# Expert tiles in rounds of 4, 8 and 24, each drained by itself, and fill rows issued by ScalarE

**Trace summary.** The page is one execution under the profiler, slowest core; times in us unless marked ns, Lnnn a source line. Parts: engine busy times, 40 slices in busy tenths (PEclk is TensorE's granted clock), DMA queues, the critical chain, the costliest instruction groups (busy, mean ns, idle before and its releaser), DMA issues.

```text
span 133.6 us, 2528 instructions
## 1 busy us (share of the span) xinstructions
PE 80.5 (60%) x509; PEld 65.8 (49%) x509; DVE 84.4 (63%) x428; ACT 78.6 (59%) x276; POOL 72.3 (54%) x81
## 2 busy tenths in 40 slices
PE   6889989597699000299950899989498940000000
PEld 2438554383298000199950899979488830000000
DVE  0549989993999792021886058989889989910000
ACT  4076798795786385056760179999699971520000
POOL 4040027287777777787100006878787878777720
PEclk9999999999779975556998569999999995555555
DMA  4895781101111598867983757777763111111100
GB/s 123 243 351 156 203 269 45 49 21 58 47 63 42 127 256 242 177 128 213 110 97 102 172 133 208 195 189 236 190 188 87 36 36 48 44 39 56 39 17 0
DMA packets 17055, 16.81 MB, mean 126 GB/s; under 512 B 2796, under 2 KB 14334, under 8 KB 17040
## 3 DMA queue, kind: packets, MB, share of 16 engines
q1 hardware_dynamic: 14432, 11.86, 36.8%
q0 software_dynamic: 2176, 4.35, 9.7%
q10 hardware_dynamic: 432, 0.44, 1.1%
HBM read 11.24 MB, written 5.66 MB: 127 GB/s over the span
## 4 chain that ended last, share of the span: by engine, by line
SPq 23%; PE 14%; issue 13%; DMA 13%; DVE 12%; POOL 11%; ACT 7%; POOLq 1%; DVEq 0%
SPq L263 10%; SPq L258 7%; POOL rows_by_expert L602 6%; POOL out_dram L606 5%; DMA rows_by_expert<-blank 5%; SPq L221 4%; DMA rows_by_expert<-rows,slot 3%; PE token_banks L328 3%; PE gate_banks L313 3%; DMA router_w<-router_w_dram 3%; DMA xg<-rows_by_expert 2%; PE token_banks L334 2%; SPq L280 2%; PE gate_banks L310 2%; ACT rows L472 2%
## 5 line engine op out<-in xcount | busy, mean ns | idle before, releaser
L606 POOL DMA_INDIRECT out_dram<-y,xg x36 | 36.3, 1009 | 27.3 <-ACT y L513 19.4
L602 POOL DMA_INDIRECT rows_by_expert<-rows,slot x32 | 32.6, 1020 | 23.3 <-DVE slot L759 11.2
L513 ACT ACTIVATE y<-y,nmr,rstd 128x128 f32<-128x128 f32 x36 | 15.5, 486 | 5.6 <-DVE nmr L856 5.6
L359 PE MATMUL gate_banks<-cf,xg 128*128 128x128 f32 x18 | 4.4, 336 | 17.4 <-DMA xg<-rows_by_expert 17.4
L864 DVE SCALAR_TENSOR_TENSOR y<-y,score,xg 128x128 f32<-128x128 f32 x36 | 11.7, 348 | 0.3
L506 ACT ACTIVATE hgT<-token_banks,b 128x128 f32<-128x128 f32 x36 | 10.2, 373 | 2.6 <-PE token_banks L370 2.6
L385 PE MATMUL gate_banks<-w,hgT 128*128 x72 | 11.2, 306 | 0.3 <-ACT hgT L506 0.2
L359 PEld LDWEIGHTS gate_banks<-cf,xg 128*128 128x128 f32 x18 | 2.4, 165 | 18.3 <-DMA xg<-rows_by_expert 9.2
L861 DVE TENSOR_TENSOR y<-gate_banks,b 128x128 f32<-128x128 f32 x18 | 5.5, 317 | 9.3 <-PE gate_banks L385 9.3
L370 PE MATMUL token_banks<-xgT,w1x 128*128 128x128 f32 x72 | 11.2, 307 | 0.0
L313 PE MATMUL gate_banks<-xT,gate_w 128*128 128x512 f32 x16 | 9.2, 658 | 3.2 <-ACT keep L465 3.2
(11 more groups left out here) (125 smaller groups left out, 190.0 us busy)
## 6 DMA issues: line engine op xcount, KB each, us to landing
w1x<-w_dram SPq DMA_DIRECT2D x36, 128.0 KB, 2.9
xg<-rows_by_expert SPq DMA_DIRECT2D x36, 68.5 KB, 2.3
xT<-xT_dram SPq DMA_DIRECT2D x7, 256.0 KB, 6.2
out_dram<-y,xg POOLq DMA_INDIRECT x36
rows_by_expert<-blank SPq DMA_DIRECT2D x8, 68.5 KB
b<-b_dram SPq DMA_DIRECT2D x1, 512.0 KB, 7.1
rows_by_expert<-rows,slot POOLq DMA_INDIRECT x32, 2.6
rows_by_expert<-blank SPq DMA_DIRECT2D x1, 479.5 KB, 8.5
```

The source lines that it names most:

```text
L513: nc.scalar.activation(y[:, i, :], y[:, i, :], ACT.Identity, bias=nmr2[:, i:i + 1], scale=rstd2[:, i:i + 1]).then_inc(y_done, 1)
L602: nc.gpsimd.indirect_dma_start(out=xs_dram, out_offset=bass.IndirectOffsetOnAxis(ap=slot[:, t:t + 1], axis=0), in_=rows[:, t, :], in_offse ...
L606: nc.gpsimd.indirect_dma_start(out=out_d, out_offset=bass.IndirectOffsetOnAxis(ap=token_of(i), axis=0), in_=y[:, i, :], in_offset=None, bo ...
```

**Old kernel.**

- time, median of 3 runs: 134.28 us (133.88 to 136.61)
- the profiled execution: 135.5 us, its span 133.6 us
- TensorE busy: 80.5 us (60%)
- VectorE busy: 84.4 us (63%)
- ScalarE busy: 78.6 us (59%)
- GpSimd busy: 72.3 us (54%)
- mean granted TensorE clock: 0.823 of full speed

**Computes.**

```python
k = x @ Wz.T + bz                                  # x: 8 batches x 512 tokens x 128
pre = x @ Wh.T + bh
# minGRU in logs; the same as h[t] = sigmoid(-k) * h[t-1] + sigmoid(k) * g(pre), h[-1] = 0.5
h = jnp.exp(log_x)[:, 1:]
x = _layernorm(x + h)
# top-1 mixture of 8 experts over the 4096 tokens
logits = (x @ w_red) @ (wg / norm(wg)).T
scores, idx = max(softmax(logits)), argmax(softmax(logits))
hid = gelu(x @ W1[idx] + b1[idx])                  # 128 -> 256
o = (hid @ W2[idx] + b2[idx]) * scores             # 256 -> 128
out = _layernorm(x + o)
```

**Modification.** Tiles are worked in three rounds of 4, 8 and 24, so there are three tables. The first is made with unit 1 (batches 1 and 2), placed after the scan of batch 5; the second with unit 2, the third with unit 3. The loops of TensorE, ScalarE and VectorE run round by round: within a round they are as before, at its end VectorE computes the deviation of the round's last tiles and ScalarE normalizes all that are left, before either begins the next round. The eight stores of fill rows move from SyncE's queue to ScalarE's, after the load of the Gelu table and ahead of the first copy of a transposed pair. On SyncE the store of the spare blank rows moves behind the loads of w2 and b2, and in the last round w1 of 12 tiles is issued before the rows are waited for.

```diff
--- before.py
+++ after.py
@@ -18,13 +18,14 @@
 
 UNITS = [[0], [1, 2], [3, 4], [5, 6, 7]]
 UNIT_OF = [u for u, batches in enumerate(UNITS) for _ in batches]
-TABLE_UNIT = [2, 3]
-DONE = [0, 12]
+TABLE_UNIT = [1, 2, 3]
+DONE = [0, 4, 12]
 LAST = len(DONE) - 1
 MAIN = 36
 REST = (N + E * (P - 1)) // P - MAIN
-LISTED = [12, MAIN + REST - 12]
+LISTED = [4, 8, MAIN + REST - 12]
 PAIRS = MAIN // 2
+ROUNDS = [(a // 2, b // 2) for a, b in zip(DONE, DONE[1:] + [MAIN])]
 QUADS = [(q, q + 2) for q in range(0, PAIRS - 2, 2)] + [(PAIRS - 2, PAIRS - 1), (PAIRS - 1, PAIRS)]
 
 
@@ -37,6 +38,9 @@
 
 
 WARM = 9
+
+
+AHEAD = 12
 
 
 
@@ -154,8 +158,8 @@
         tsum = sb("tsum", [P, max(LISTED)])
         toff = sb("toff", [P, max(LISTED)])
         tprod = sb("tprod", [P, max(LISTED), E])
-        texp = [sb(f"texp{r}", [P, LISTED[r]], i32) for r in range(2)]
-        trow = [sb(f"trow{r}", [P, LISTED[r]], i32) for r in range(2)]
+        texp = [sb(f"texp{r}", [P, LISTED[r]], i32) for r in range(len(DONE))]
+        trow = [sb(f"trow{r}", [P, LISTED[r]], i32) for r in range(len(DONE))]
         used_rows = sb("used_rows", [P, 1], i32)
 
         blank = sb("blank", [P, W])
@@ -199,7 +203,7 @@
         sgap_done, tanh_done, gate_done, score_done = (sem(n) for n in (
             "score_gap_done", "score_tanh_done", "score_gates_done", "score_done"))
         sc = sem("score_chain")
-        scattered = sems("rows_scattered_for_round", 2)
+        scattered = sems("rows_scattered_for_round", len(DONE))
         xg_done, w1_done = sems("expert_rows_loaded", PAIRS), sems("w1_of_pair_loaded", PAIRS)
         xT_done, xgT_done, up_done, gelu_done = sem("x_transposed"), sem("xgT_copied"), sem("up_done"), sem("gelu_done")
         down_done, o_read = sem("down_done"), sem("o_read")
@@ -244,13 +248,13 @@
             sp.dma_start(router_w[:, :], router_w_d).then_inc(ld_rt, 16)
             for s in range(1, B):
                 sp.dma_start(xT[:, tok(s)], xT_d[:, tok(s)]).then_inc(ld_x[s], 16)
-            sp.wait_ge(blank_ready, 1)
-            sp.dma_start(xs_dram[SPARE:ROWS, :].rearrange("(t p) c -> p t c", p=P),
-                         blank[:, :].unsqueeze(1).to_broadcast([P, SPARE_TILES, W])).then_inc(blank_stored, 16)
             sp.wait_ge(z_done, 2)
             sp.dma_start(b1[:, :], b1_d).then_inc(ld_b1, 16)
             sp.dma_start(w2[:, :, :, :], w2_d.rearrange("e (k p) c -> p e k c", p=P)).then_inc(ld_w2, 16)
             sp.dma_start(b2[:, :], b2_d.rearrange("e c -> (e c)").partition_broadcast(P)).then_inc(ld_b2, 16)
+            sp.wait_ge(blank_ready, 1)
+            sp.dma_start(xs_dram[SPARE:ROWS, :].rearrange("(t p) c -> p t c", p=P),
+                         blank[:, :].unsqueeze(1).to_broadcast([P, SPARE_TILES, W])).then_inc(blank_stored, 16)
 
             def load_w1(i):
                 e = experts_of(ENG.SP, i, 4)
@@ -266,26 +270,27 @@
                 return sum(TB * len(b) for u, b in enumerate(UNITS) if round_of_unit(u) == r)
 
             sp.wait_ge(table_done, 1)
-            for i in range(0, DONE[1], 4):
+            load_w1(0)
+            sp.wait_ge(scattered[0], 16 * scatters(0))
+            load_rows(0)
+            sp.wait_ge(table_done, 2)
+            load_w1(4)
+            load_w1(8)
+            sp.wait_ge(scattered[1], 16 * scatters(1))
+            load_rows(4)
+            load_rows(8)
+
+            sp.wait_ge(table_done, 3)
+            for i in range(DONE[LAST], DONE[LAST] + AHEAD, 4):
                 load_w1(i)
-            sp.wait_ge(scattered[0], 16 * scatters(0))
-            for i in range(0, DONE[1], 4):
+            sp.wait_ge(scattered[LAST], 16 * scatters(LAST))
+            sp.wait_ge(filled, 16 * E)
+            sp.wait_ge(blank_stored, 16)
+            load_rows(DONE[LAST])
+            for i in range(DONE[LAST] + 4, MAIN, 4):
                 load_rows(i)
-
-            sp.wait_ge(blank_stored, 16)
-            sp.wait_ge(fill_done, 1)
-            for e0 in range(0, E, 4):
-                at = load_values(ENG.SP, fill[0:1, e0:e0 + 4], SPARE - P, "an expert has at most N rows of its REG")
-                for i in range(4):
-                    sp.dma_start(xs_dram[bass.ds(at[i], P), :], blank[:, :]).then_inc(filled, 16)
-            sp.wait_ge(table_done, 2)
-            load_w1(DONE[1])
-            sp.wait_ge(scattered[1], 16 * scatters(1))
-            sp.wait_ge(filled, 16 * E)
-            for i in range(DONE[1], MAIN, 4):
-                load_rows(i)
-                if i + 4 < MAIN:
-                    load_w1(i + 4)
+                if i + AHEAD - 4 < MAIN:
+                    load_w1(i + AHEAD - 4)
 
             with sp.If(rest_used(ENG.SP, sp) > (MAIN - DONE[LAST]) * P):
                 e = experts_of(ENG.SP, MAIN, REST)
@@ -418,18 +423,19 @@
             x_part(7)
             h_part(7)
             rank(3)
-            x_transpose(0)
-            x_transpose(1)
-            up(0)
-            for q in range(PAIRS):
-                if q + 2 < PAIRS:
-                    x_transpose(q + 2)
-                if q + 1 < PAIRS:
-                    up(q + 1)
-                if q % 2 == 0:
-                    pe.wait_ge(table_done, round_of(2 * q) + 1)
-                    e = experts_of(ENG.PE, 2 * q, 4)
-                down(q, e[2 * (q % 2):2 * (q % 2) + 2])
+            for first, end in ROUNDS:
+                x_transpose(first)
+                x_transpose(first + 1)
+                up(first)
+                for q in range(first, end):
+                    if q + 2 < end:
+                        x_transpose(q + 2)
+                    if q + 1 < end:
+                        up(q + 1)
+                    if q % 2 == 0:
+                        pe.wait_ge(table_done, round_of(2 * q) + 1)
+                        e = experts_of(ENG.PE, 2 * q, 4)
+                    down(q, e[2 * (q % 2):2 * (q % 2) + 2])
 
             with pe.If(rest_used(ENG.PE, pe) > (MAIN - DONE[LAST]) * P):
                 e = experts_of(ENG.PE, MAIN, REST)
@@ -512,6 +518,15 @@
                 for i in (2 * q, 2 * q + 1):
                     nc.scalar.activation(y[:, i, :], y[:, i, :], ACT.Identity, bias=nmr2[:, i:i + 1],
                                          scale=rstd2[:, i:i + 1]).then_inc(y_done, 1)
+
+            def fill_up():
+
+                act.wait_ge(blank_ready, 1)
+                act.wait_ge(fill_done, 1)
+                for e0 in range(0, E, 4):
+                    at = load_values(ENG.Activation, fill[0:1, e0:e0 + 4], SPARE - P, "an expert has at most N rows of its REG")
+                    for i in range(4):
+                        act.dma_start(xs_dram[bass.ds(at[i], P), :], blank[:, :]).then_inc(filled, 16)
 
             act.dma_start(xT[:, tok(0)], xT_d[:, tok(0)]).then_inc(ld_x[0], 16)
             act.wait_ge(eps_ready, 2)
@@ -543,23 +558,25 @@
             normalize(6)
             normalize(7)
             nc.scalar.activation(warm_act[:, :], eps[:, :], ACT.Gelu)
+            fill_up()
             LAG = 5
-            copy_xT(0)
-            copy_xT(1)
-            quad_gates(0)
-            for q in range(PAIRS):
-                if q % 2 == 0:
-                    act.wait_ge(table_done, round_of(2 * q) + 1)
-                    e = experts_of(ENG.Activation, 2 * q, 4)
-                gelu(q, e[2 * (q % 2):2 * (q % 2) + 2])
-                if q + 2 < PAIRS:
-                    copy_xT(q + 2)
-                if q % 2 == 1 and q + 1 < PAIRS:
-                    quad_gates((q + 1) // 2)
-                if q >= LAG:
-                    normalize2(q - LAG)
-            for q in range(PAIRS - LAG, PAIRS):
-                normalize2(q)
+            for first, end in ROUNDS:
+                copy_xT(first)
+                copy_xT(first + 1)
+                quad_gates(first // 2)
+                for q in range(first, end):
+                    if q % 2 == 0:
+                        act.wait_ge(table_done, round_of(2 * q) + 1)
+                        e = experts_of(ENG.Activation, 2 * q, 4)
+                    gelu(q, e[2 * (q % 2):2 * (q % 2) + 2])
+                    if q + 2 < end:
+                        copy_xT(q + 2)
+                    if q % 2 == 1 and q + 1 < end:
+                        quad_gates((q + 1) // 2)
+                    if q >= first + LAG:
+                        normalize2(q - LAG)
+                for q in range(max(first, end - LAG), end):
+                    normalize2(q)
 
             with act.If(rest_used(ENG.Activation, act) > (MAIN - DONE[LAST]) * P):
                 e = experts_of(ENG.Activation, MAIN, REST)
@@ -953,6 +970,7 @@
             candidate(5)
             gated(5)
             scan(5)
+            table(0)
             route(2)
             candidate(6)
             gated(6)
@@ -961,20 +979,22 @@
             candidate(7)
             gated(7)
             scan(7)
-            table(0)
+            table(1)
             route(3)
             slots(3)
-            table(1)
```

(23 more changed lines are left out.)

**Outcome.** The edit cost 4.6% of the run time.

| | before | after |
|---|---|---|
| time, median | 134.69 us (4 runs) | 140.81 us (140.19 to 142.32, 4 runs) |
| ratio, 95% interval | | 1.046 [1.037, 1.055] |
| span of the profiled execution | 133.6 us | 139.0 us |
| mean granted TensorE clock | 0.823 | 0.803 |
| GpSimd busy | 72.3 us | 71.3 us |

The change made the kernel slower by 4.6%; the ratio compares fast executions, while the medians are over all of them, and single executions of one kernel lie up to 5% apart, so each time stands with its lowest and highest.

What follows compares the result with a forecast made beforehand. GpSimd's output scatters were taken to set the end: the last round's first output near 104 us plus 37.1 us gave 141 us, the time within a microsecond. Predicted 140.8 us, range 136.0 to 144.0, slower at 0.74.

Steps and rivals of the forecast that it cites:

- GpSimd's output scatters set the end, and the last round ends a fixed 37.1 us after its first output: On GpSimd: 23 x 1.31 + 6.9 = 37.1 us follow the last round's first output, put near 104 us.
- ScalarE's order makes every round drain: On ScalarE: it normalizes all tiles of a round before it copies the next one's transposes.
- TensorE falls to the lower clock between rounds: On TensorE: idle some 6 us between rounds, then four ups of a pair take 1.92 us instead of 1.06; both restarts charged.
- The eight fill issues hold ScalarE's first copy back by 5.4 us: On ScalarE: issues stand between the Gelu load, ending at 51.9, and the first copy, put at 57.4 against 56.5 before.
- The rounds: Second round starts near 71.5 us; it takes about 17 us, to 88.5; the third about 15.5 us to its first output.
- the deviation chain at a round's end: At ends of rounds: two deviation chains take 2.0 us each, with 0.44 us per tile behind.
- The sum: Whole kernel: first output near 104 plus 37.1 gives 141 us, with the time within a microsecond of it.
- the 96.5 at which the change would have broken even: On GpSimd: the change gains only if the last round's first output starts before 96.5 us; it was put later.
- the fill to be the only one: On SyncE: the second round's rows wait for the fill, which begins at 60.1 and takes 5.35 us; the change removes that wait.

**Why the forecast was right, and where its terms were off.**

The main cause of the slowdown is that the loops are drained twice. With the loops over all pairs in one round again and everything else of the change kept, the kernel took 132.2 us (129.7 to 135.8) against 140.8 (140.2 to 142.3) with both drains and 135.0 (133.1 to 137.3) for the kernel before. So the drains cost some 8.6 us. The rest of the change doesn't cost time; that it gains the 2.8 us between the other two medians isn't shown, since their ranges overlap.

1. *GpSimd's output scatters set the end, and the last round ends a fixed 37.1 us after its first output.* Right. The first output of the last 24 tiles started at 102.50 us, and the span ended 36.5 us later; GpSimd took 1.288 us for each step and never waited in between. The 12 outputs that go out early start 13.3 us sooner than the first one did, but this lead is used up: behind the fourth and the twelfth the engine stands idle for 10.42 and 9.86 us.

2. *ScalarE's order makes every round drain.* Right. It waited 6.34 us for the deviation of the first round before it normalized and copied on. But order alone is a small part: with the next round's first two copies moved ahead of the last normalizations the kernel took 138.8 us, 2.0 us less. What is left was not taken apart by a run. The traces show a chain through the engines that runs empty and fills again: in the first drain VectorE works for 5.6 us before ScalarE can normalize (60.39 to 66.02 us), and TensorE has nothing to do from 61.98 us on; after the restart six pairs come before an output. In the program ScalarE normalizes five pairs behind the Gelu, so in the last round 10.0 of the 15.7 us to the first output lie between its first and its sixth Gelu (89.40 and 99.43 us). Whether a shorter distance would make the rounds cheap is the obvious rival, and no run changed it.

3. *TensorE falls to the lower clock between rounds.* Right. It stood idle for 6.03 and 7.28 us, the granted clock fell to 0.50, and four ups of one pair took 2.08 us instead of 1.06. With filler products in the pauses they took 1.16 us and the kernel 137.5 us, so the clock accounts for 3.3 of the 8.6 us. The rest stays at the full clock.

4. *The eight fill issues hold ScalarE's first copy back by 5.4 us.* This term was mis-sized, the largest error of the sum. I added the issues behind the Gelu table load. In the trace the first starts at 49.68 us, beside the last normalizations, and only 1.52 us lie open before the copy at 54.24 us, where I had 57.4. That is 3.9 us less of issue, while the table load itself ended 0.8 us later than before the change. With the stores back on SyncE the kernel took 138.0 us, 2.8 us less: 1.5 us of open issue, and 0.9 us because TensorE then came back to the full clock sooner.

5. *The rounds.* From first copy to first copy the first round took 13.4 us (67.61 - 54.24; I had 14.1) and the second 19.2 us (86.78 - 67.61; I had 17, with no working). The second was the worse estimate. All of its eight tiles are normalized at its end, with two waits for VectorE, 3.18 us for the first four and 2.23 us for the last four; the forecast named only the deviation chain at a round's end. The third took 15.7 us to its first output (I had 15.5).

6. *The sum.* It gave a span of 141 us, and the span was 139.0; the time lies 2.0 us above the span, not within one. The forecast's terms for the last round add up a little differently from what it had: 5.5 us for the first pair and 2.1 for each of five more are 16.0 us to the first output, not 15.5, and 23 steps of 1.31 us with 6.9 behind them are 37.0 us, not 37.1. The errors of -3.2 us (first copy), -0.7, +2.2, +0.2 and -0.6 (end) add up to -2.1, and the 2.0 us of the last step take them back. The median came out at the forecast to a tenth of a microsecond, by luck; the terms are good to 2 or 3 us each. The range and the side don't rest on that luck: the last round's first output at 102.50 us is 6 us past the 96.5 at which the change would have broken even.

What I hadn't seen is that the drains don't add. With one drain after 4 tiles the kernel took 132.9 us, 0.7 us more than with none; with one after 12 tiles 135.8 us, 3.6 more; with both 140.8 us, 8.6 more. Before the last rows arrive GpSimd has no outputs to write anyway, so a drain hides in that wait once. Its idle time between the last row scatter and the last output, pauses of 0.3 us left out, shows this without the scatter of the times:

| kernel | idle time of GpSimd, us |
|---|---|
| before the change | 16.67 |
| no drain | 13.43 |
| one drain after 4 tiles | 1.82 + 11.61 = 13.43 |
| one drain after 12 tiles | 5.08 + 9.72 = 14.80 |
| both drains | 2.47 + 10.42 + 9.86 = 22.75 |

Of the 2.9 us between the medians with one drain, these traces show 1.4. Where the rest comes from stays open: the profiled execution with the drain after 12 tiles was the fastest of its ten, the one with the drain after 4 tiles the slowest of its four.

The move of the fill rows also brought less to the last round than its share of SyncE's queue suggests. SyncE no longer issues them, 5.35 us, but the last round's row loads begin at 70.15 us, only 1.4 us sooner than before the change (71.57 us), because they now wait for the row scatters, for 5.3 us. So one wait was exchanged for another, where the forecast took the fill to be the only one. The Trainium skill (page "Trainium Kernel Development and Optimization", Key Constraints) says that issuing DMAs from several engines saves only the issuing sequencer's time. Here no more than that was saved: 1.4 of the 5.35 us of issue, the rest going into the wait for the scatters.

**What to carry to other kernels.**

A queue at the end of a pipeline gains from an early start only if it stays fed: add up its idle time between its first and last item, not the time of its first item. Before a loop is cut into rounds that drain, count what one restart costs until the next output (here 15.7 us) against the work which the last stage has in stock (here 4 outputs of 1.29 us, then 8), and overlap the rounds where the stock is smaller. A stage that works several items behind its neighbour adds that distance to every restart. Judge such a cut by the last stage's idle time in a trace, and by several executions, when the time scatters by more than the effect. DMA issues that stand behind running instructions of an engine cost it only the part that isn't covered by them.

**What the runs showed of the hardware.**

- ScalarE's DMA issues run beside its own activations: the first fill issue starts at 49.68 us while normalizations go on to 51.20 us, and two fall within the table load of 1.28 us (at 51.21 and 52.19 us). An issue takes 0.34 to 0.45 us (median 0.36) and the first three start 0.52 us apart; I had expected the eight to follow the table load as one block.
- With filler products in its pauses TensorE's granted clock was 1.00 from 62.7 to 100.5 us, through both drains, and the products behind them took 1.16 us instead of 2.08. The mean granted clock of that execution was 0.862, against 0.803 with the pauses.
- The start of the first copy differed from execution to execution, 53.2 to 57.4 us in seven traces of kernels whose first halves are nearly the same. So the start times of two single traces of this kernel can differ by up to 4 us without a cause in the change; distances within one trace are the safer measure.
